# A graph network's scatter: bands loaded, added on VectorE and stored, in place of accumulating DMA

**Trace summary.** How to read it: one execution, slowest core, us unless ns; L and a number is a source line. 1 busy time by engine, 2 the same in 40 slices (tenths; PEclk the granted TensorE clock), 3 DMA queues, 4 the chain that set the end, 5 groups by cost and what they waited for, 6 DMA issues and landing times. The chain is left out here.

```text
span 5301.3 us, 118273 instructions
## 1 busy us (share of the span) xinstructions
PE 4543.1 (86%) x29424; PEld 3660.2 (69%) x29424; DVE 2923.1 (55%) x8277; ACT 1786.1 (34%) x3641; POOL 3233.3 (61%) x3577
## 2 busy tenths in 40 slices
PE   7799999987999999888999999206999999569953
PEld 6677777767777777686777777105888898444433
DVE  3345544533444545434545544576777676765577
ACT  2222222222222222232222222464444444223367
POOL 1488888842888888616888888115888888000034
PEclk9999999999999999999999999657999999889965
DMA  7788888878778778697878888577999999550257
GB/s 264 226 186 186 186 185 187 186 196 281 153 156 156 155 156 155 130 313 176 156 156 155 156 156 156 158 278 183 195 193 193 192 193 183 165 197 0 90 198 277
DMA packets 722928, 962.64 MB, mean 182 GB/s; under 512 B 98375, under 2 KB 602758, under 8 KB 722854
## 3 DMA queue, kind: packets, MB, share of 16 engines
q0 software_dynamic: 315568, 455.80, 44.6%
q1 hardware_dynamic: 403910, 504.85, 31.9%
q10 hardware_dynamic: 3376, 1.12, 0.1%
HBM read 580.16 MB, written 381.22 MB: 181 GB/s over the span
## 5 line engine op out<-in xcount | busy, mean ns | idle before, releaser
L742 POOL DMA_DIRECT2D sums<-window_sums_m x1176 | 1081.7, 1409 | 148.2 <-issue 82.6
L674 POOL DMA_INDIRECT gathered_m<-sums,numbers_m x784 | 785.1, 1001 | 259.4 <-issue 246.1
L1090 ACT COPY window_sums_m<-ps_sum_m 128x512 f32<-128x512 f32 x588 | 315.7, 589 | 1407.4 <-PE ps_sum_m L1031 1397.8
L1017 PE MATMUL ps_turn_m<-target_row_m,windows_m 128*128 128x128 f32 x4704 | 624.4, 276 | 0.0
L973 PE MATMUL ps_msg_m<-Wm2n_sb,hidden_m 128*128 128x128 f32 x4704 | 579.5, 276 | 2.7 <-issue 2.7
L1017 PEld LDWEIGHTS ps_turn_m<-target_row_m,windows_m 128*128 128x128 f32 x4704 | 575.7, 193 | 0.0
L1031 PE MATMUL ps_sum_m<-messages_m,spread_m 128*128 128x128 f32 x4704 | 573.6, 275 | 2.4 <-DVE messages_m L1145 2.4
L1133 DVE TENSOR_SCALAR hidden_m<-ps_hidden_m,bm_col 128x512 f32<-128x512 f32 x294 | 220.9, 751 | 604.1 <-PE ps_hidden_m L963 604.1
L1145 DVE TENSOR_TENSOR messages_m<-ps_msg_m,bm2n_all 128x512 f32<-128x512 f32 x294 | 203.3, 691 | 635.5 <-PE ps_msg_m L973 635.5
L959 PE MATMUL ps_hidden_m<-turned_m,Wm_sb 128*128 128x512 f32 x1176 | 553.3, 593 | 0.0
L963 PE MATMUL ps_hidden_m<-turned_m,Wm_sb 128*128 128x512 f32 x1176 | 552.6, 592 | 0.0
(11 more groups left out here) (181 smaller groups left out, 7242.6 us busy)
## 6 DMA issues: line engine op xcount, KB each, us to landing
sums<-window_sums_m POOLq DMA_DIRECT2D x588, 128.0 KB
sums<-window_sums_m POOLq DMA_DIRECT2D x294, 192.0 KB
sums_in_u<-sums SPq DMA_DIRECT2D x98, 512.0 KB, 4.0
sums<-new_sums_u POOLq DMA_DIRECT2D x98, 512.0 KB, 4.4
windows_m<-sums SPq DMA_DIRECT2D x392, 128.0 KB
near_offsets_m<-near_table SPq DMA_DIRECT2D x294, 128.0 KB
windows_m<-sums SPq DMA_DIRECT2D x196, 192.0 KB
attn_sums<-zeros SPq DMA_DIRECT2D x99, 272.0 KB, 3.0
```

Of the source, the lines that this page charges most:

```text
L674: pool.indirect_dma_start(out=into, out_offset=None, in_=table, in_offset=bass.IndirectOffsetOnAxis(ap=index, axis=0)).then_inc(s["gathere ...
L742: pool.dma_start(window_of(table, bases[j], j), rows_in, accum_op=ALU.add).then_inc(s["scattered"][b][j], 16)
L1017: mm = pe.matmul(to, windows[b][:, FIRST[j] + c, :], target_row[b][:, FIRST[j] + c, :], start=(c == 0), stop=(c == SPANS[j] - 1))
L1090: last = act.copy(window_sums[b][:, 4 * u:4 * u + 4, :].rearrange("p c f -> p (c f)"), ps_sum[u][:, :])
```

**Timings so far.**

| | before |
|---|---|
| median of 3 runs | 5308.12 us (5308.09 to 5314.36) |
| profiled execution: its time / its span | 5303.13 us / 5301.3 us |
| mean granted TensorE clock | 0.935 of full speed |
| PE (matmul) / PEld (weight load) busy | 4543.1 us (86%) / 3660.2 us (69%) |
| DVE / ACT / POOL busy | 2923.1 us (55%) / 1786.1 us (34%) / 3233.3 us (61%) |
| DMA queue 0 (GpSimd's) / queue 1 (SP's), share of 16 engines | 44.6% / 31.9% |
| HBM read / written | 580.16 MB / 381.22 MB |

**Task.**

```python
for _ in range(3):                                   # the passes
    e = jnp.concatenate([h[src], h[dst]], axis=-1)
    e = jax.nn.relu(e @ Wm1 + bm1)
    e = e @ Wm2 + bm2
    m = jax.ops.segment_sum(e, dst, num_segments=n_nodes)
    h = jax.nn.relu(jnp.concatenate([h, m], axis=-1) @ Wn + bn)
...
score = K[src] * Q[dst] * (1.0 / np.sqrt(dh)) * Eh   # attention
s = jnp.exp(jnp.clip(jnp.sum(score, axis=-1), -5.0, 5.0))
msg = V[src] * s[:, :, None]
wV = jax.ops.segment_sum(msg, dst, num_segments=N)
Z = jax.ops.segment_sum(s, dst, num_segments=N)
```

**Modification.** In the passes no DMA accumulates any more. SP loads the present rows of all four windows (the bands) from the table of sums, three groups behind its other loads and after the store of the group before has landed, stream by stream. VectorE adds them to the sums in PSUM, in three parts, and ScalarE's DMA queue stores the result. Only the targets of streams one and two (3 chunks) are picked from loaded windows; those of streams three and four are gathered and transposed. TensorE sums a group's messages one step later than before, between the next group's first and second layer, and the messages have two buffers. In the attention streams one and two go the new way (load, add, store, four groups behind), streams three and four are still accumulated by GpSimd, and the targets of stream four are gathered. The setup also tests that windows of nearby groups lie in order.

```diff
+LAG = 6
+PARTS = ((0, 1), (3,), (2,))
+PART_AT = (0, 3, 6)
...
+PASS_PLAN = Plan(picked=(0, 1), returned_parts=(0, 1, 2))
+ATTEND_PLAN = Plan(picked=(0, 1, 2), returned_parts=(0,))
...
-def gather_and_add_windows(g, s, pool, runs, gathers, window, n_pairs):
+def load_base(g, eng, i, b, j):
+
+    return eng.value_load(g.bases[0:1, bass.ds(i * 2 * TILES + b * TILES + j, 1)], min_val=0, max_val=g.N - WINDOW)
+
+
+def gather_and_add_windows(g, s, pool, runs, gathers, window, n_pairs, plan):
 
 
     def add_group(i, b):
-        bases = [pool.value_load(g.bases[0:1, bass.ds(i * 2 * TILES + b * TILES + j, 1)], min_val=0,
-                                 max_val=g.N - WINDOW) for j in range(TILES)]
+        if not plan.accumulated:
+            return
+        bases = {j: load_base(g, pool, i, b, j) for j in plan.accumulated}
         pool.wait_ge(s["result_ready"][b], i + runs + 1)
 
-        wait_for_scatters(s, pool, 1 - b, i + runs + b)
+        wait_for_scatters(s, pool, 1 - b, i + runs + b, plan.accumulated)
         gate(g, pool)
-        for j in range(TILES):
+        for j in plan.accumulated:
             table, rows_in = window(b, j)
             pool.dma_start(window_of(table, bases[j], j), rows_in, accum_op=ALU.add
                            ).then_inc(s["scattered"][b][j], 16)
...
-def load_windows(g, s, sp, runs, i, b, table, windows):
+def load_bands(g, s, sp, runs, i, b, table, bands, plan):
+
+
+    bases = {j: load_base(g, sp, i, b, j) for j in plan.returned}
+    for j in plan.returned:
+        sp.wait_ge(s["scattered"][1 - b][j], 16 * (i + runs + b))
+        gate(g, sp)
+        sp.dma_start(bands[b][:, chunks_in_sums(j), :].rearrange("p c f -> p (c f)"), window_of(table, bases[j], j)
+                     ).then_inc(s["bands_loaded"][b], 16)
+
+
+def return_bands(g, s, act, runs, i, b, bases, window, plan):
+
+
+    for u in plan.returned_parts:
+        act.wait_ge(s["bands_added"][b], (i + runs) * len(plan.returned_parts) + u + 1)
+        gate(g, act)
+        for j in PARTS[u]:
+            table, rows_in = window(b, j)
+            act.dma_start(window_of(table, bases[j], j), rows_in).then_inc(s["scattered"][b][j], 16)
+
+
+def load_windows(g, s, sp, runs, i, b, table, windows, plan):
 
 
     sp.wait_ge(s["target_rows_picked"][b], i + runs)
     gate(g, sp)
-    for j in PICKED:
-        base = sp.value_load(g.bases[0:1, bass.ds(i * 2 * TILES + b * TILES + j, 1)], min_val=0,
-                             max_val=g.N - WINDOW)
+    for j in plan.picked:
+        base = load_base(g, sp, i, b, j)
...
             def windowed(sp):
-                for i in loop(sp, 0, PAIRS):
-                    for b in range(2):
-                        load_offsets(g, s, sp, runs, i, b, g.near_table, near_offsets, "target_rows_found")
-                        load_windows(g, s, sp, runs, i, b, table, windows)
-                        zero(i, b)
+                def step(i, b, with_bands):
+                    load_offsets(g, s, sp, runs, i, b, g.near_table, near_offsets, "target_rows_found")
+                    load_windows(g, s, sp, runs, i, b, table, windows, plan)
+                    zero(i, b)
+                    if with_bands:
+                        load_bands(g, s, sp, runs, *ahead(i, b, -3), g.sums[k % 2], bands, plan)
+
+                step(0, 0, False)
+                step(0, 1, False)
+                step(1, 0, False)
+                step(1, 1, True)
+                for i in loop(sp, 2, PAIRS):
+                    step(i, 0, True)
+                    step(i, 1, True)
+                for b in range(3):
+                    load_bands(g, s, sp, runs, *ahead(PAIRS, b, -3), g.sums[k % 2], bands, plan)
...
             def turn_sources(i, b):
-                pe.wait_ge(s["gathered"][b], (i + runs + 1) * 16 * GATHERS)
-                pe.wait_ge(s["turn_copied"][0], (i + runs) * 2 + b)
+                n = (i + runs) * 2 + b
+                pe.wait_ge(s["gathered"][b], (i + runs + 1) * 16 * plan.gathers)
+                pe.wait_ge(s["turn_copied"][0], n)
                 turn(b, 0, s["ends_turned"][0])
-
-            def pick_targets(i, b, tiles):
-
-                if tiles[0] == 0:
-                    pe.wait_ge(s["turn_copied"][1], (i + runs) * 2 + b)
-                    pe.wait_ge(s["target_rows_found"][b], i + runs + 1)
-                    pe.wait_ge(s["windows_loaded"][b], (i + runs + 1) * 16 * len(PICKED))
-                for j in tiles:
+                if plan.fetched:
+                    pe.wait_ge(s["turn_copied"][1], n)
+                    for j in plan.fetched:
+                        mm = pe.transpose(ps_turn[1][:, j * P:(j + 1) * P], gathered[b][1][:, j, :], g.ident[:, :])
+                    mm.then_inc(s["ends_turned"][1], 1)
+
+            def pick_targets(i, b):
+
+                pe.wait_ge(s["turn_copied"][1], (i + runs) * 2 + b)
+                pe.wait_ge(s["target_rows_found"][b], i + runs + 1)
+                pe.wait_ge(s["windows_loaded"][b], (i + runs + 1) * 16 * len(plan.picked))
+                for j in plan.picked:
                     to = ps_turn[1][:, j * P:(j + 1) * P]
-                    if j in FETCHED:
-                        mm = pe.transpose(to, gathered[b][1][:, j, :], g.ident[:, :])
-                        continue
                     for c in range(SPANS[j]):
                         mm = pe.matmul(to, windows[b][:, FIRST[j] + c, :], target_row[b][:, FIRST[j] + c, :],
                                        start=(c == 0), stop=(c == SPANS[j] - 1))
-                if tiles[-1] == TILES - 1:
-                    mm.then_inc(s["target_rows_picked"][b], 1)
+                mm.then_inc(s["target_rows_picked"][b], 1)
 
             def sum_windows(i, b):
                 n = (i + runs) * 2 + b
                 pe.wait_ge(s["messages_ready"], n + 1)
                 pe.wait_ge(s["spread_ready"][b], i + runs + 1)
 
-                pe.wait_ge(s["result_ready"][1 - b], i + runs + b)
-                for j in halves[0] + halves[1]:
-                    u, at = place_of(j)
-                    for c in range(SPANS[j]):
-                        mm = pe.matmul(ps_sum[u][:, (at + c) * D:(at + c + 1) * D], spread[b][:, FIRST[j] + c, :],
-                                       messages[:, j, :], start=True, stop=True)
-                mm.then_inc(s["combined"], 1)
+                pe.wait_ge(s["bands_added"][1 - b], (i + runs + b) * len(plan.returned_parts))
+                if plan.accumulated:
+                    pe.wait_ge(s["result_ready"][1 - b], i + runs + b)
+                for u, streams in enumerate(PARTS):
+                    for j in streams:
+                        at = part_of(j)[1]
+                        for c in range(SPANS[j]):
+                            mm = pe.matmul(ps_sum[u][:, (at + c) * D:(at + c + 1) * D],
+                                           spread[b][:, FIRST[j] + c, :], messages[b][:, j, :],
+                                           start=True, stop=True)
+                    mm.then_inc(s["combined"], 1)
 
             def windowed(pe):
 
-                def step(i, b, last):
-                    then = (i + b, 1 - b)
+                def step(i, b, first, last):
+                    then, earlier = ahead(i, b, 1), ahead(i, b, -1)
                     first_layer(i, b)
                     if not last:
                         turn_sources(*then)
-                        pick_targets(*then, [0, 1])
+                    if not first:
+                        sum_windows(*earlier)
                     second_layer(i, b)
                     if not last:
-                        pick_targets(*then, [2, 3])
-                    sum_windows(i, b)
+                        pick_targets(*then)
 
                 turn_sources(0, 0)
-                pick_targets(0, 0, [0, 1, 2, 3])
-                for i in loop(pe, 0, PAIRS - 1):
-                    step(i, 0, False)
-                    step(i, 1, False)
-                step(PAIRS - 1, 0, False)
-                step(PAIRS - 1, 1, True)
+                pick_targets(0, 0)
+                step(0, 0, True, False)
+                step(0, 1, False, False)
+                for i in loop(pe, 1, PAIRS - 1):
+                    step(i, 0, False, False)
+                    step(i, 1, False, False)
+                step(PAIRS - 1, 0, False, False)
+                step(PAIRS - 1, 1, False, True)
+                sum_windows(PAIRS - 1, 1)
...
             def copy_window_sums(i, b):
 
-                wait_for_scatters(s, act, b, i + runs)
-                act.wait_ge(s["combined"], (i + runs) * 2 + b + 1)
-                for u in range(2):
-                    last = act.copy(window_sums[b][:, 4 * u:4 * u + 4, :].rearrange("p c f -> p (c f)"),
-                                    ps_sum[u][:, :])
-                last.then_inc(s["result_ready"][b], 1)
+                n = (i + runs) * 2 + b
+                bases = {j: load_base(g, act, i, b, j) for j in plan.returned}
```

(185 more changed lines are left out.)

145 lines of the change are left out of this document (71 added, 74 removed).

**Predicted.** It expected the bands' circuit and loaded DMA engines to hold the passes' step at 8.9 us, above TensorE's 8.35. Passes save 103 us, attention 29: 5308 - 132 = 5176 us, range 4990 to 5370.

**After the run.** Change in run time: +24.4%.

| | before | after |
|---|---|---|
| median | 5308.1 us | 6600.2 us (6584.45 to 6646.09) |
| ratio after / before | | 1.2445 (95% interval 1.2418 to 1.2473) |
| span of the profiled execution | 5301.3 us | 6593.5 us |
| mean granted TensorE clock | 0.935 | 0.860 |

The kernel is 24% slower, and none of the forecast bounds holds. Where the time went is read first from the stages. A step is the work on one group of 512 edges; here it is the start of the last record of one line minus the start of the first, over 97 steps: the second layer's line for the passes, the line of the sums for the attention. The last group's own extent, some 11 us at most, lies in the difference too and makes a step at most 0.1 us too long.

What follows compares the result with a forecast made beforehand.

Steps and rivals of the forecast that it cites:

- forecast bounds: Whole kernel: 4990 to 5370 us around 5176 us, with chance 0.70 of faster by over 0.2%.
- its costing by throughput: Attention: GpSimd's issues take 7.7 of 9.0 us a group; one fewer gives perhaps 0.3 us, 29 us in all.
- the wait for the loaded bands: Passes: bands landing late must be added before the next targets are copied; the attention got no figure for it.
- the round trip of the bands: Passes: load, add, store, next load in SP's issue order, helping hold the step at 8.9 us.
- the 8.35 us of TensorE's work: Passes: fewer target picks cut TensorE's step from 9.25 to 8.35 us, 265 us over 294 groups if it stays the limit.
- its strongest rival: Passes: the bands' circuit lasts 9.7 us and becomes the step, about 5440 us; slower by over 0.2% had chance 0.24.
- The mis-sized term: Passes, SP's queue: issuing two windows and four bands after the picks would take about 5.8 us.
- the scaling: Passes: from four window issues in 3.86 us to about 5.8 us for two windows and four bands.
- 7.5 to 8.7 us of DMA time a step: Passes: DMA engines' estimated load after the change, from 7.4 us before; about 1 us more in the first pass.
- four gathers at a third to a half: Passes, queue 0: additions, a half to two thirds of its 5.0 us, go; the gathers left grow by half.

**Why the prediction was wrong.**

**The main cause.** The prediction forecast 5176 us, faster; the change took 6600.2 us, and 942 of the 1292 us lost between the profiled executions are the attention's, where a step (one group of 512 edges) went from 8.92 to 18.63 us. The cause is an order that closes on itself. The third part of a group's sums reuses the bank of PSUM that the first part filled. Before, ScalarE's copy freed it at once; now VectorE's addition frees it, which needs the group's bands, and SP issues these behind windows that wait for picks which TensorE has finished only just before, in the same step. TensorE stood 9.1 us a step for it. With only the attention's loads of bands moved ahead of those windows the step was 10.04 us and the time 5814.7 us.

The trace of before has the same wait on the bank, harmless in its old form (waits of the kernel before, 3700 to 4500 us, the weight loads of the sums):

```profile
PEld ps_sum_t L1559 <- ACT window_sums_t L1633: 7.5, 43, 0.3
```

7.5 us in 800 us: asking what will release this bank after the change, and what that stands behind, leads to the closed order before anything is run.

**The step that failed for the attention** was its costing by throughput. The prediction counted seven issues of GpSimd in place of eight, took 0.3 us off the step, and put the wait for the loaded bands, which it did follow in the passes, at nothing here. That wait measured 9.1 us a step. No engine was the limit afterwards: TensorE was busy 157 of 300 us, GpSimd 110, and the DMA engines had a share of 0.43. A change that adds a hop (load, add, store) to a stage has to be followed step by step through the queue that issues it.

**TensorE's clock** made it somewhat dearer. In the attention the granted clock was 0.99 before (4000 to 4300 us) and 0.77 after (4500 to 4800 us), a mean of its two levels, 2.4 and 1.2 GHz. After the waits of 9 us TensorE came back at the slow one: the projection's matmuls behind them took 584 ns in the mean (kernel after, 4500 to 4800 us), against 385 ns in the kernel before (4000 to 4300 us):

```profile
L1664 PE MATMUL ps_kv_t<-Wqkv_sb,sources_t_t 128*128 128x256 f32 x128 | 52.4, 584 | 0.0
L1521 PE MATMUL ps_kv_t<-Wqkv_sb,sources_t_t 128*128 128x256 f32 x266 | 64.4, 385 | 0.0
```

With the attention's bands loaded first the clock was 0.93.

**The passes: right mechanism, wrong size.** The prediction expected the round trip of the bands to keep the step at 8.9 us, above the 8.35 us of TensorE's work. The step became 10.76, 10.34 and 10.31 us, more even than the 9.7 us of its strongest rival. The mis-sized term is the time from the first window's issue to the bands' addition. It was put at 5.8 us to the last issue, from the old window loads, and the landing was left without a number. In the trace after:

```profile
1700.25 1.63 SPq L870 DMA_DIRECT2D windows_m<-sums  x2
1704.96 2.11 SPq L848 DMA_DIRECT2D bands_m<-sums  x4
```

The last band is out at 1704.96 + 2.11 = 1707.07, 6.8 us after the first window's issue, and the addition that waits for it starts at 1709.81, another 2.7 us later. Part of the 5.8 us was the scaling: four issues in 3.86 us are three gaps of (3.86 - 0.33) / 3 = 1.18 us and one issue of 0.33 us, so six at that spacing would be 6.2 us. Four bases are read one after the other, about 0.54 us each, before the first band goes out. With one base read for the four bands, so that all four load rows from one place, and nothing else changed, the kernel took 6226.25 us, 374 us less; with the bands put ahead of the windows in the passes alone, 6197.62 us. Not every step pays in full: between 1700 and 2000 us VectorE waited for the bands in 22 of 29 steps, 103.6 us in all.

The bands reach TensorE through VectorE's order. In the kernel after (timeline of VectorE, second pass):

```profile
1709.81 1.35 DVE L1269 TENSOR_TENSOR window_sums_m<-ps_sum_m,bands_m 128x384 f32<-128x384 f32 x3 [6.34 <-DMA bands_m<-sums]
1711.08 0.68 DVE L1259 TENSOR_TENSOR messages_m<-ps_msg_m,bm2n_all 128x512 f32<-128x512 f32 x1
1711.68 0.68 DVE L1252 TENSOR_SCALAR turned_m<-ps_turn_m 128x512 f32<-128x512 f32 x1
```

The copy of the next targets, for which TensorE's first layer waits, stands behind an addition that waited 6.34 us for its bands. The Trainium skill, "PSUM — Partial Sum Buffer", section "Engine vs sequencer instructions", says that VectorE's queue is strictly first in, first out; the trace agrees, as the copy starts 1.87 us after the late addition's start and not before.

**TensorE's own work** was estimated well enough but did not set the step. With the loads of the bands put ahead of the windows in the passes and in the attention alike, TensorE was busy 292.33 of 300 us in the second pass, at 8.74 us a step: 8.5 us of work against the 8.35 forecast, where it had been busy without a gap at 9.27 us a step before. The gain in the passes appears once the queue is in order: the second and third pass fell from 9.27 to 8.74 and 8.78 us.

**The DMA engines** were no reason for the loss. The prediction took 7.5 to 8.7 us of DMA time a step; in the kernel with both reorderings it was 6.2 us. There queue 0 with six gathers took 19.7% of 8.74 us, 1.72 us, where the prediction had put four gathers at a third to a half of the 4.96 us that the queue took before (53.6% of 500 us over 54 groups). If a gather costs the same in both kernels, the four accumulating DMAs had taken about 4.96 - 1.72 x 4 / 6 = 3.8 us, an estimate from these rows.

**What stays open.** With both reorderings the kernel took 5364.05 us, 1.0095 of before. In the first pass the rest is SP's stream: with one base read in place of four its step fell from 9.66 to 8.92 us. In the other passes SP's stream and the round trip of store, load and addition seem to tie at 8.74 us, as the step stayed there when three reads went; shortening the round trip was not tried. The attention stayed about 1.1 us a step above before; its remaining wait of 1.6 us for the addition was seen in the trace and not tested, nor was a bank of its own for the third part of the sums.

**What to carry to other kernels.**

When a DMA that accumulates is replaced by load, add and store, follow one group through every queue: write down what frees each buffer and which instructions stand ahead of that release in the queue that issues it. A load that a step needs must not stand behind one that waits for the same step, and the cure can be the order of two calls. Count the issuing engine's register reads and issues as work, as one does an engine's.

**What the runs showed of the hardware.**

- A read of a base from SBUF into a register of SP costs about 0.54 us, and several add up (2.91 us with four, 1.28 us with one, from the last window to the first band). The load itself is 0.27 us of that in the trace of the kernel after (median of 288); register instructions around it are the rest. In the first pass of the kernel with both reorderings SP's queue showed no wait at all in 300 us and set a step of 9.66 us; three reads fewer made it 8.92 us. The Trainium skill, "DMA: Bandwidth & Descriptors", section "Issuing engines are not separate DMA queues", calls the sequencer's time to initiate a DMA usually small beside the DMA itself. For a single issue this trace agrees (0.33 us for a band of the attention, which landed 1.8 to 2.2 us after its issue); what set the first pass's step was the sum of a step's eight issues and six reads in one queue.
- Plain loads and stores were not dearer for the DMA engines than accumulating: with both reorderings, the stores of all bands took 17.6% of 8.74 us, 1.5 us a step, and their loads about 1.8 us (queue 1's 33.5%, of which the bands are 524 of 852 KB; an estimate), 3.3 us together, where the four accumulating DMAs had taken about 3.8 us by the estimate above.
- The order of issues in SP's queue alone was worth 19% of the time: with the four loads of bands of a step of the passes and the two of a step of the attention moved ahead of the windows, it went from 6600.2 to 5364.05 us, with the same arithmetic and the same bytes.
